# K projected before Q, first scores moved between the last Q products, V's bias moved to the division, and the early loads, fills and splits reordered

### What is the reference?

```python
xn = layernorm(x)
h = xn @ W1 + b1                       # graph part, then agg, batch norm, relu, W2, agg
q = relu(xn @ Wq.T + bq); k = relu(xn @ Wk.T + bk); v = xn @ Wv.T + bv
k_sum = k.sum(-1)                      # per head and key position
attn = einsum('bhnd,bhmd->bhnm', q, k) / (k_sum + 1e-6)   # k_sum varies along n
attn = softmax(attn)
mix = (attn @ v) @ Wo.T + bo
x = x + gnn(xn) + mix
x = x + ffn(layernorm(x))
```

### What was edited?

V's bias is no longer added when V is made: high and low parts are taken from PSUM, and the bias is added where the attention output has been divided by its row sums (rows of the softmax add to one). The K products come before the Q products, so the key sums lie inside the stage, and the first two steps' scores lie between the tiles of the last Q product. Loads of key rows and of the weights for K and Q, the fills of the count tables, the layernorm factors, the comparisons and the splits of weights are put in another order; the third tile of the output's normalisation comes ahead of the counts.

```diff
         PARTS = [(0, 4), (4, NB)]
+        QK_BANK = [n % 4 for n in range(18)] + [4, 5, 7, 3, 4, 5]
         KEY_V = 8
         KEY_QK = [0, 1, 2, 2, 3, 4, 4, 5, 5]
+        KEY_LOAD = {1: 2, 2: 3, 4: 4, 5: 5, 6: 6, 7: 7, 8: 8, 9: 9}
         KEY_FULL = KEY_V + KEY_QK[-1]
         CL_SET = [0, 1, 2, 3, 4, 0, 1, 4, 0, 1]
         IDX_CHUNKS = [0, 1, 2, 4, 6, 8, 10, 12] + list(range(13, NKC + 1))
-        COPY_OF = [0, 1, 0, 1] + [(2, 0, 1)[c % 3] for c in range(EC - 4)]
+        COPY_OF = [0, 1] * 6 + [(2, 0, 1)[c % 3] for c in range(EC - 12)]
         C_PARTS = [(0, 4), (4, 7), (7, NB)]
         ROOTS = [(0, 7), (7, NB)]
...
             sp.wait_ge(key_out, 16)
             load_keys(0)
             load_keys(1)
-            for r, w in enumerate((WqT, WkT)):
+
+            def load_weight(r, w):
                 sp.wait_ge(w_lo, r + 1)
                 sp.dma_start(WRAW[r][:, :, :], w_view(w)).then_inc(w_in[2 + r], 16)
...
             for b in range(NB):
                 sp.wait_ge(v_lo, b + 1)
                 sp.dma_start(v_dram[:, :, blk(b)], VV[:, :, b, :].bitcast(F32)).then_inc(v_out, 16)
-                if b >= 2:
-                    load_keys(b)
+                if b in KEY_LOAD:
+                    load_keys(KEY_LOAD[b])
+                if b == 3:
+                    load_weight(0, WkT)
+                if b == 5:
+                    load_weight(1, WqT)
             for j in range(2 * NPAIR):
-                sp.wait_ge(qk_lo, NT * (j + 1))
-                pr, d = j % NPAIR, (q_dram if j < NPAIR else k_dram)
-                sp.dma_start(d[0, blk(pr), :], QH[j % 2][:, :].bitcast(F32)).then_inc(qk_out[j % 2], 16)
-                sp.dma_start(d[1, blk(pr), :], QL[j % 2][:, :].bitcast(F32)).then_inc(qk_out[j % 2], 16)
-                for n in range(KEY_V + KEY_QK[j] + 2, min(KEY_V + KEY_QK[j + 1] + 2, KEY_FULL)):
-                    load_keys(n)
                 if j == NPAIR + 1:
-
                     sp.wait_ge(v_out, 16 * NB)
                     sp.wait_ge(qk_out[0], 32 * (NPAIR // 2 + 1))
                     load_stack(0, 0, 0)
                     load_stack(0, 0, 1)
                     load_values(0, 0)
+                sp.wait_ge(qk_lo, NT * (j + 1))
+                pr, d = j % NPAIR, (k_dram if j < NPAIR else q_dram)
+                sp.dma_start(d[0, blk(pr), :], QH[j % 2][:, :].bitcast(F32)).then_inc(qk_out[j % 2], 16)
+                sp.dma_start(d[1, blk(pr), :], QL[j % 2][:, :].bitcast(F32)).then_inc(qk_out[j % 2], 16)
+                for n in range(KEY_V + KEY_QK[j] + 2, min(KEY_V + KEY_QK[j + 1] + 2, KEY_FULL)):
+                    load_keys(n)
             sp.wait_ge(qk_out[0], 32 * NPAIR)
             sp.wait_ge(qk_out[1], 32 * NPAIR)
             def load_half(n):
...
                     out=c_dram[r], out_offset=bass.IndirectOffsetOnAxis(ap=key_idx[0:EP, c:c + 1], axis=0),
                     in_=key_val[0:EP, c:c + 1], in_offset=None, compute_op=ALU.add).then_inc(scat_done[r], 16)
-            for m in range(5):
+            for m in range(4):
                 fill(m)
-            scatter(0)
+            for c in range(4):
+                scatter(c)
+            fill(4)
+            for c in range(4, 8):
+                scatter(c)
             fill(5)
-            for c in range(1, 64):
+            for c in range(8, 64):
                 scatter(c)
             gp.wait_ge(h1_done, NB)
             gp.wait_ge(ks_ps, 1)
...
                                      ACT.Copy).then_inc(xt_hi, 1)
             def v_high(b):
-                act.wait_ge(v_biased, b + 1)
-                nc.scalar.activation(VV[:, :, bass.ds(b, 1), 0:DH].rearrange("p h a d -> p (h a) d"),
-                                     vt[:, bass.ds(b % 2, 1), :].rearrange("p a (h d) -> p (a h) d", h=H),
+                act.wait_ge(v_ps, b + 1)
+                nc.scalar.activation(VV[:, :, b, 0:DH], PS[:, b % 2 + 2, :].rearrange("p (h d) -> p h d", h=H),
                                      ACT.Copy).then_inc(v_hi, 1)
             def x_norm(b):
-                act.wait_ge(ln_ready, 1 if b < 4 else 2)
+                act.wait_ge(ln_ready, 1 if b < 4 else 2 if b < 7 else 3)
                 nc.scalar.activation(X[:, b, :], X[:, b, :], ACT.Identity, scale=rstd[:, b:b + 1],
                                      bias=nbias[:, b:b + 1]).then_inc(xn_ready, 1)
             act.dma_start(e_dst[:, :, :], dst.rearrange("(k r p) -> r k p", k=KK, p=EP)).then_inc(edge_in, 16)
             act.dma_start(e_src[:, :, :], src.rearrange("(k r p) -> r k p", k=KK, p=EP)).then_inc(edge_in, 16)
-            for r, vec in enumerate((bq, bk, gamma, beta, fb1)):
+            for r, vec in enumerate((bq, bk, gamma, beta, bv, fb1)):
                 n = vec.shape[0] // P
                 act.dma_start(vec_rows[r * KC:r * KC + n, :], vec.rearrange("(c p) -> c p", p=P)).then_inc(vec_in, 16)
-            act.dma_start(bv_all[:, :], row_bcast(bv)).then_inc(bias_in, 16)
             act.dma_start(b1_all[:, :], row_bcast(b1)).then_inc(bias_in, 16)
-            xt_high(0)
             act.wait_ge(w_in[0], 16)
             weight_high(0)
+            xt_high(0)
             xt_high(1)
             act.wait_ge(w_in[1], 16)
             weight_high(1)
                 v_high(b)
                 if b + 2 < NB:
                     xt_high(b + 2)
-                if b < 3:
-                    x_norm(2 * b + 4)
-                    x_norm(2 * b + 5)
+                for n in ((4, 5), (6,), (7, 8), (9,))[b] if b < 4 else ():
+                    x_norm(n)
             for n in range(2):
                 act.wait_ge(w_in[n + 2], 16)
...
             def first(p):
                 return type(p) is int and p == 0
+            for j in range(2 * NPAIR):
+                pr = j % NPAIR
+                bias = (bk_sb if j < NPAIR else bq_sb)[:, pr:pr + 1]
+                if j >= 2:
+                    act.wait_ge(qk_out[j % 2], 32 * (j // 2))
+                if 2 <= j <= NPAIR:
+                    act.wait_ge(ks_read, j - 1)
+                if j == NPAIR + 1:
+                    act.wait_ge(ks_ps, 1)
+                for t, (c0, w) in enumerate(TILES):
+                    n = NT * j + t
+                    act.wait_ge(qk_ps, n + 1)
+                    nc.scalar.activation(QF[j % 2][:, c0:c0 + w], PS[:, QK_BANK[n], 0:w], ACT.Relu, bias=bias)
+                    nc.scalar.activation(QH[j % 2][:, c0:c0 + w], PS[:, QK_BANK[n], 0:w], ACT.Relu,
+                                         bias=bias).then_inc(qk_act, 1)
+                    if n == NT * (2 * NPAIR - 1):
+                        exp_step(0, 0)
+
+
             def att_steps(p):
-                for i in range(2 * NB):
+                for i in range(0 if p > 0 else 2, 2 * NB):
                     if i > 0:
                         exp_step(p, i - 1)
                     elif not first(p):
...
             sums_high(2)
             out_step(NPAIR - 1, NB - 1)
-            def on_high(t):
+            def on_high(t, p):
                 c0, w = TILES[t]
-                for p in range(NPAIR):
-                    act.wait_ge(on_f, NPAIR * t + p + 1)
-                    nc.scalar.activation(ON[0][:, p, c0:c0 + w], OP[:, p, c0:c0 + w], ACT.Copy).then_inc(on_hi, 1)
+                act.wait_ge(on_f, NPAIR * t + p + 1)
+                nc.scalar.activation(ON[0][:, p, c0:c0 + w], OP[:, p, c0:c0 + w], ACT.Identity,
+                                     bias=bv_sb[:, p:p + 1]).then_inc(on_hi, 1)
             def project_out(b):
                 act.wait_ge(wo_ps, b + 1)
...
                                 PS[:, bass.ds(b % 2, 1), :].rearrange("p a (c t) -> p (a c) t", c=KC),
                                 XT[0][:, :, bass.ds(b * P, P)].bitcast(F32), ALU.subtract).then_inc(xt_lo, 1)
-            def v_bias(b):
-                ve.wait_ge(v_ps, b + 1)
-                V.tensor_tensor(one(vt[:, bass.ds(b % 2, 1), :]), one(PS[:, bass.ds(b % 2 + 2, 1), :]), bv_all[:, :],
-                                ALU.add).then_inc(v_biased, 1)
             def v_low(b):
                 ve.wait_ge(v_hi, b + 1)
-                V.tensor_tensor(VV[:, :, bass.ds(b, 1), DH:P].rearrange("p h a d -> p (h a) d"),
-                                vt[:, bass.ds(b % 2, 1), :].rearrange("p a (h d) -> p (a h) d", h=H),
-                                VV[:, :, bass.ds(b, 1), 0:DH].rearrange("p h a d -> p (h a) d").bitcast(F32),
-                                ALU.subtract).then_inc(v_lo, 1)
-
+                V.tensor_tensor(VV[:, :, b, DH:P], PS[:, b % 2 + 2, :].rearrange("p (h d) -> p h d", h=H),
+                                VV[:, :, b, 0:DH].bitcast(F32), ALU.subtract).then_inc(v_lo, 1)
+
+            weight_low(0)
             xt_low(0)
-            weight_low(0)
             xt_low(1)
             weight_low(1)
+            ve.wait_ge(const_done, 1)
+            link(V.tensor_scalar(later[:, :], before[:, :], 256.0, 1.0, ALU.mult, ALU.add))
+            ve.wait_ge(key_ps, 1)
```

(183 more changed lines are left out.)

### What did one profiled run look like?

How to read it: one execution, slowest core, us unless ns; L and a number is a source line. 1 busy time by engine, 2 the same in 40 slices (tenths; PEclk the granted TensorE clock), 3 DMA queues, 4 the chain that set the end, 5 groups by cost and what they waited for, 6 DMA issues and landing times.

```text
span 683.1 us, 10274 instructions
## 1 busy us (share of the span) xinstructions
PE 635.3 (93%) x3731; PEld 549.4 (80%) x3731; DVE 518.9 (76%) x1195; ACT 363.4 (53%) x597; POOL 372.4 (55%) x218
## 2 busy tenths in 40 slices
PE   2994989998999999999999999998999979999897
PEld 2873878887899998999899989976787858888774
DVE  6864975533899999998999899978972976465575
ACT  3230244522798888889888888953422233210450
POOL 3146888846678877787878788862229500000000
PEclk9997999996899999999999999999999999999999
DMA  9998869798476554646464711129470000200004
GB/s 314 374 382 226 183 153 274 203 249 233 89 140 124 76 98 75 114 77 110 75 114 55 133 2 3 2 29 375 165 253 0 1 0 1 70 0 1 1 0 150
DMA packets 104230, 84.10 MB, mean 123 GB/s; under 512 B 70461, under 2 KB 83023, under 8 KB 104182
## 3 DMA queue, kind: packets, MB, share of 16 engines
q1 hardware_dynamic: 34834, 72.54, 36.1%
q0 software_dynamic: 68672, 10.23, 13.4%
q10 hardware_dynamic: 676, 0.69, 0.3%
HBM read 54.85 MB, written 28.24 MB: 122 GB/s over the span
## 4 chain that ended last, share of the span: by engine, by line
PE 75%; DVE 16%; issue 3%; ACT 3%; DMA 2%; SPq 1%; ACTq 0%; DVEq 0%
PE PS L1300 15%; PE PS L1375 13%; PE PS L1401 12%; PE PS L1388 12%; PE PS L1561 7%; PE PS L1495 3%; PE PS L1452 3%; PE PS L1531 3%; PE PS L1611 2%; DMA krow<-key_scratch 2%; DVE sn L973 2%; PE PS L1340 2%; DVE pt1l L981 1%; DVE key_eq L867 1%; DVE ln_st L826 1%
## 5 line engine op out<-in xcount | busy, mean ns | idle before, releaser
L525 POOL DMA_INDIRECT count_scratch<-key_val,key_idx x160 | 321.8, 2011 | 89.4 <-DMA count_scratch<-key_val,key_idx 49.1
L973 DVE TENSOR_SCALAR_CACHE_REDUCE sn<-PS,negr 128x1250 f32<-128x1250 f32 x80 | 121.5, 1519 | 19.8 <-PE PS L1375 18.9
L636 ACT ACTIVATE pr<-sn,negmax 128x1250 f32<-128x1250 f32 x80 | 106.7, 1334 | 12.3 <-DVE sn L973 11.9
L1375 PE MATMUL PS<-ks,qs 128*128 128x512 f32 (+1 forms) x480 | 108.9, 363 | 3.8 <-DVE sn L973 3.8
L1388 PE MATMUL PS<-ident,pr 128*128 128x128 f32 x800 | 104.6, 276 | 2.5 <-ACT pr L636 1.7
L1388 PEld LDWEIGHTS PS<-ident,pr 128*128 128x128 f32 x800 | 90.1, 142 | 10.0 <-ACT pr L636 2.5
L1375 PEld LDWEIGHTS PS<-ks,qs 128*128 128x128 f32 x480 | 81.5, 196 | 16.2 <-DVE sn L973 5.0
L646 ACT ACTIVATE pt1h<-PS 128x512 fp32r<-128x512 f32 x80 | 55.0, 701 | 19.6 <-PE PS L1388 19.2
L646 ACT ACTIVATE pt0h<-PS 128x512 fp32r<-128x512 f32 x80 | 55.3, 702 | 16.2 <-PE PS L1388 15.6
L981 DVE TENSOR_TENSOR pt1l<-PS,pt1h 128x512 fp32r<-128x512 f32 x80 | 62.3, 817 | 2.1 <-ACT pt1h L646 2.0
L981 DVE TENSOR_TENSOR pt0l<-PS,pt0h 128x512 fp32r<-128x512 f32 x80 | 62.1, 817 | 0.8 <-ACT pt0h L646 0.8
(11 more groups left out here) (212 smaller groups left out, 1338.0 us busy)
## 6 DMA issues: line engine op xcount, KB each, us to landing
qs<-q_scratch SPq DMA_DIRECT2D x16, 640.0 KB, 6.2
count_scratch<-zeros POOLq DMA_DIRECT2D x6, 1600.0 KB, 13.1
cl<-count_scratch SPq DMA_DIRECT2D x30, 320.0 KB, 5.2
krow<-key_scratch SPq DMA_DIRECT2D x13, 500.0 KB, 5.7
v_scratch<-VV SPq DMA_DIRECT2D x10, 512.0 KB, 5.3
ks<-k_scratch SPq DMA_DIRECT2D x16, 320.0 KB, 7.0
vs<-v_scratch SPq DMA_DIRECT2D x8, 640.0 KB, 4.0
krow_half<-key_scratch SPq DMA_DIRECT2D x14, 250.0 KB, 3.7
```

The source lines that it names most:

```text
L525: nc.gpsimd.indirect_dma_start(out=c_dram[r], out_offset=bass.IndirectOffsetOnAxis(ap=key_idx[0:EP, c:c + 1], axis=0), in_=key_val[0:EP, c ...
L636: nc.scalar.activation(PR[i % 2][:, 0:T], SN[i % 2][:, :], ACT.Exp, scale=-1.0, bias=negmax[:, i % 2:i % 2 + 1], accum_out=rowsum[:, bass. ...
L973: V.tensor_scalar(SN[i % 2][:, :], ps_flat[:, 0:T], negr[:, bass.ds(g, 1)], None, ALU.mult, ALU.min, accum_out=negmax[:, i % 2:i % 2 + 1]) ...
L1375: last = MM(PS[:, t, 0:w], QS[s][:, part, blk(i % NB)], KS[s][:, c0:c0 + w], start=part == 0, stop=part == 1)
```

### How long did it take before?

| | |
|---|---|
| median of 3 runs | 687.95 us (686.06 to 688.94) |
| the profiled execution | 684.91 us |
| its span in the trace | 683.1 us |
| TensorE products (PE) | 635.3 us, 93% |
| TensorE weight loads (PEld) | 549.4 us, 80% |
| VectorE (DVE) | 518.9 us, 76% |
| GpSimd (POOL) | 372.4 us, 55% |
| ScalarE (ACT) | 363.4 us, 53% |
| share of PE in the chain that ended last | 75%; DVE 16%, DMA 2% |

### What happened to the run time?

The kernel now needs 1.4% more time.

The changed kernel took 696.56 us (median of 4 runs, 693.57 to 699.90) against 688.45 us for the kernel before on the same chip: a ratio on record of 1.0135, 95% interval 1.0099 to 1.0172 (the quotient of the two medians is 1.0118). It is slower, where 12 us less were forecast. The profiled execution took 699.46 us and has a span of 696.6 us.

A forecast was written before the change was run, and what follows sets the result against it. TensorE, busy for 93% of the span, was taken to bound the kernel. Savings of 10 - 3 + 2 + 2.5 + 1.5 = 13 us, less 1 us for late first stacks, gave 12 us and 676 us, range 668 to 685.

The forecast's parts named there:

- About 10 of the 11.4 us that TensorE waited for the low half of x come back: V and first-graph products: issuing the third chunk of key rows earlier and using it later returns about 10 us.
- 3 us are given back at the end of the V stage: End of V and first-graph products: TensorE waits for DVE to clear the last blocks, 3 us charged beside 2.2 already waited.
- TensorE bounds the kernel, so its saved waits shorten the time: Whole kernel: TensorE is busy 93% of the span; the change wins only where it waits or idles through its sequence.
- Key sums inside the stage save 2 us: Going into attention: two key sums took 6.21 us against 2.13 for one inside the stage; moving them saves about 2.
- First scores among the last Q products save 2.5 us, and late stacks cost 1 us: Entry to attention: two of three DVE waits hidden, second score waits for ScalarE, 2.5 us saved; late first stacks cost 1.
- 1.5 us are saved at the output projection: Before the output projection: the 2.4 us wait for the third tile goes, low-half bias costs part; 1.5 us saved.
- The way to a slower time that was named, key rows as late as before in the V stage: V stage: DMA saturated, the 10 us stay, early Q and K stacks hold TensorE about 7 us: 692 us; slower chance 0.06.

### Why was the prediction wrong?

The main cause of the 1.35% lies in the way into attention. DVE compares edge keys from the fifth attention step on. With the first two steps moved ahead it came to that step at 173.9 us and waited 10.8 us for a load of key rows; TensorE waited 10.0 us behind it, and attention ended at 452.5 us instead of 446.8, though the products of K and Q had begun 10.3 us sooner. With the order of Q and K, the key sums and the first attention steps put back and the rest of the change kept, attention ended at 434.9 us, and the ratio to the kernel before fell from 1.0135 (1.0099 to 1.0172) to 1.0022 (0.9976 to 1.0069). With only those key rows loaded early it ended at 438.4 us, so by these traces that wait, with the slower clock after it, is 14.0 of the 17.6 us.

That no repair made the kernel faster has a second cause. The graph part uses edge counts that 160 scatters, in series on GpSimd, add up in DRAM, and the change made these later as well: the last starts at 462.7 us instead of 454.7. In the changed kernel's trace DVE finds the counts ready, so this cost nothing there; but with the way into attention put back DVE waits 8.0 us for them, and with the key rows loaded early 8.1 us (ratio 1.0066). With the key rows early and the fills and scatters in their old order DVE waits 2.7 us, and the ratio is 0.9978 (0.9936 to 1.0020): the loss is gone, and no gain is clear of noise.

Two steps of the forecast failed, the third and the sixth below.

- **About 10 of the 11.4 us that TensorE waited for the low half of x come back.** Right: 1.4 us were left, and the products of K and Q began at 81.9 instead of 92.3 us. (The 11.87 us read as DVE's wait for key rows are those of the load; DVE itself waited 15.3 us there, and in the changed kernel not at all.) The reason given was the loading and use of key rows; the order of the fills alone, in the kernel before, also took this wait down to 5.4 us.
- **3 us are given back at the end of the V stage.** Right in kind: that wait was 4.8 us, where 2.2 us were waited before.
- **TensorE bounds the kernel, so its saved waits shorten the time.** This step failed. The forecast followed the chain that ended last and asked nowhere how far the next one lay behind. Serial scatters, 2.3 us each at best, reached their last 8 us after attention's end in the kernel before. DVE first used the counts 13.5 us after the start of the last scatter (468.2 and 454.7); where it waits for them it is 9.1 to 10.1 us. So the counts lay ready some 4 us before their use, an estimate from these rows, and not much more could be won by the TensorE side alone. With the way into attention put back, attention ended 11.9 us sooner than in the kernel before, and the time was the same.
- **The order of fills and scatters.** The forecast left it out of the sum. Alone, in the kernel before, it moved the last scatter from 454.7 to 470.8 us and made the kernel slower by 1.04% (0.35% to 1.73%): each scatter waits for the former landing in the same copy, and with fills between them four waited 18.9 us where five had waited 9.1. In the changed kernel it weighs less: with the key rows early, the old order brought the last scatter from 465.5 to 462.5 us only.
- **Key sums inside the stage save 2 us.** Mostly wrong: each took 2.13 us as forecast, but two products behind them took 8.6 us, where 7.0 is usual, at a lower granted clock (0.50 from 102 to 105 us, behind a key sum and without a wait); in the kernel before one product paid this. By these rows some 0.3 us are left, an estimate.
- **First scores among the last Q products save 2.5 us, and late stacks cost 1 us.** This step failed, and it made the kernel slower. The stacks cost 1.7 us, but the waits for scaled scores grew from 3.8 to 5.5 us in all, since DVE begins each only after ScalarE has finished the next Q tile. (The three waits of before were read as 1.6 us each; 1.6 us was the longest, and all three came to 3.8.) And bringing the first two steps ahead brought the fifth step, where DVE compares the first late key rows, ahead of their load: 10.8 us of DVE and 10.0 us of TensorE, which the forecast put at nothing. From the first K product to attention's end the change lost 16.0 us (10.3 us sooner in, 5.7 us later out). Without the wait for key rows attention still ended 3.6 us later than with the old way in.
- **1.5 us are saved at the output projection.** Not in this trace: the 2.4 us wait went, and a wait of 6.2 us for the scaled features came, as the third tile now stands ahead of the counts on DVE. With that order put back alone the ratio was 1.0079 (1.0048 to 1.0111), and the first product with counts came later, at 506.5 us instead of 501.8; whether the order costs time or saves it stays open.
- **The way to a slower time that was named, key rows as late as before in the V stage, did not happen.** The loss came from key rows, but from the later half chunks in attention.

Why the scatters stay late with their old order (462.5 us with the key rows early) is open. The loads of the weights for K and Q now lie among the early scatters; that they are the reason was not tried. That the scatters hide a saving is supported, not shown, by leaving 40 of them out: with key rows early and the third tile of the normalisation behind the counts as before, the kernel then took 681.3 us (ratio 0.9881, 0.9832 to 0.9930), where the kernel before without them took 685.4 us (0.9929, 0.9888 to 0.9969). The intervals overlap; in the traces the first product with counts came 4.6 us sooner (490.0 against 494.7).

### What carries over to other kernels?

Before a saved wait is put into the sum, find what else must have arrived at the next point where chains meet, and read how long it had been there; a serial chain on a quiet engine with waits behind each link can lie a few microseconds behind the busy one, and then the gain ends there. When steps are moved ahead, walk each engine's program for what follows them, and check that its loads, and the buffers that these wait for, come ahead as well. If two chains have become later, mending one shows little: judge by times at the meeting point, not by the total alone.

### What did the runs show of the hardware?

A scatter's row on GpSimd is mostly 1.98 to 2.0 us, and in series the next starts 0.3 us later; the last one landed 3.8 us after its start, and among fills and loads the chain shows landings like these (kernel before with the changed fills):

```profile
47.59 7.83 DMA count_scratch<-key_val,key_idx
...
58.96 12.65 DMA count_scratch<-key_val,key_idx
...
77.45 10.23 DMA count_scratch<-key_val,key_idx
```

The Trainium skill, in Perfetto Trace Analysis, section "Per-instruction lifecycle: what the profiler-reported window actually captures", says that the row of a DMA issued by GpSimd ends when its descriptors are written and not when the data has moved; the traces agree, 1.99 us against 3.8 us. The Trainium skill, in DMA: Bandwidth & Descriptors, section "Anatomy of one DMA — SWDGE (gpsimd) path", gives about 2.0 us as the fixed cost of a DMA issued by GpSimd and does not speak of scatters; here the last scatter with addition took 3.8 us to land, and the measurement decides.

TensorE's clock was the second surprise: a wait of 6.2 us ahead of the graph part cost a further 2.8 us in slower products: the granted clock was 0.50 for 5.0 us more, and the first 60 products with counts took 14.66 us in the changed kernel and 11.86 us in the kernel before. With 40 scatters left out and the key rows early, the same start of these products (490.0 us) ended in spans of 681.3 us (coming from a wait) and 678.6 us (without one); 1.6 of the 2.7 us are slower products, 1.1 a second wait.
